# Contiguous blocks of x and weights in memory, and earlier additions of squares in phase one

**Profile.** The page is one execution under the profiler, slowest core; times in us unless marked ns, Lnnn a source line. Parts: engine busy times, 40 slices in busy tenths (PEclk is TensorE's granted clock), DMA queues, the critical chain, the costliest instruction groups (busy, mean ns, idle before and its releaser), DMA issues.

```text
span 748.3 us, 11955 instructions; the slowest of 8 cores (746.2 to 748.3 us)
## 1 busy us (share of the span) xinstructions
PE 703.1 (94%) x3209; PEld 322.4 (43%) x3271; DVE 493.5 (66%) x485; ACT 440.1 (59%) x664; POOL 373.4 (50%) x384
## 2 busy tenths in 40 slices
PE   7799999999897989999798999999999999999994
PEld 2344444444343434444343444444444444444463
DVE  0234446777676767869685758768485867768467
ACT  1244355546363635575368759485966949595653
POOL 9154766668484857849473160705225160604332
PEclk9999999999999999999899999999999999999998
DMA  8999218585659486946115061331507051341123
GB/s 119 175 174 183 69 57 140 139 161 129 165 93 218 105 196 131 246 86 182 43 53 187 1 181 45 127 99 57 170 1 226 1 168 59 110 116 46 67 113 114
DMA packets 38993, 88.91 MB, mean 119 GB/s; under 512 B 3600, under 2 KB 5648, under 8 KB 37136
## 3 DMA queue, kind: packets, MB, share of 16 engines
q1 hardware_dynamic: 31152, 67.17, 30.6%
q0 software_dynamic: 7776, 20.97, 18.1%
HBM read 75.55 MB, written 33.55 MB: 146 GB/s over the span
## 4 chain that ended last, share of the span: by engine, by line
PE 77%; issue 6%; DVE 6%; POOL 4%; DMA 4%; ACT 2%; DVEq 0%; ACTq 0%; POOLq 0%
PE b L783 39%; PE b L759 35%; DMA wdb<-wd 4%; DVE acc L594 2%; PE b L817 1%; POOL z L327 1%; POOL aa L317 1%; DVE zqs L598 1%; PE psm L792 1%; PE psq L794 1%; DVE zq L589 1%; ACT kab L452 0%; ACT aa L412 0%; DVE z L580 0%; DVE sg L552 0%
## 5 line engine op out<-in xcount | busy, mean ns | idle before, releaser
L317 POOL TENSOR_SCALAR aa<-aa 128x512 f32<-128x512 f32 x64 | 48.1, 752 | 115.3 <-ACT aa L412 111.8
L564 DVE TENSOR_TENSOR_SCAN z<-aa,carry,sg 128x512 f32<-128x512 f32 x48 | 65.9, 1373 | 58.8 <-POOL carry L324 37.5
L327 POOL TENSOR_TENSOR z<-z,xres 128x512 f32<-128x512 f32 x48 | 96.2, 2005 | 10.3 <-POOL carry L324 9.9
L783 PE MATMUL b<-kab,wob 128*128 128x512 bf16 x439 | 97.4, 379 | 0.5
L759 PE MATMUL b<-xbf,wgb 128*128 128x512 bf16 x370 | 93.0, 394 | 1.6 <-DMA wgb<-wg 1.3
L342 POOL TENSOR_TENSOR r<-r,y1a 128x512 f32<-128x512 f32 x32 | 37.2, 1183 | 114.9 <-DVE r L629 114.8
L552 DVE TENSOR_TENSOR sg<-sg,b 128x512 f32<-128x512 f32 x64 | 43.6, 681 | 73.4 <-ACT b L409 73.4
L759 PE MATMUL b<-xbf,wdb 128*128 128x512 bf16 x370 | 88.2, 379 | 2.7 <-DMA wdb<-wd 2.4
L759 PE MATMUL b<-xbf,wvb 128*128 128x512 bf16 x364 | 88.3, 381 | 0.6
L445 ACT ACTIVATE rl<-b 128x512 f32<-128x512 f32 x64 | 37.9, 593 | 75.2 <-PE b L783 62.6
L412 ACT ACTIVATE aa<-b,bpk_s 128x512 f32<-128x512 f32 x64 | 44.1, 688 | 50.3 <-PE b L759 49.0
(11 more groups left out here) (118 smaller groups left out, 1200.4 us busy)
## 6 DMA issues: line engine op xcount, KB each, us to landing
xres<-xt SPq DMA_DIRECT2D x64, 256.0 KB, 6.3
yt<-r SPq DMA_DIRECT2D x14, 1024.0 KB, 4.5
y1d<-z SPq DMA_DIRECT2D x12, 1024.0 KB, 6.0
z<-y1d SPq DMA_DIRECT2D x32, 256.5 KB, 6.9
y1a<-y1d SPq DMA_DIRECT2D x24, 256.5 KB, 7.7
xbf<-xt POOLq DMA_DIRECT2D x10, 512.0 KB, 11.1
wgb<-wg POOLq DMA_DIRECT2D x8, 256.0 KB, 35.4
wvb<-wv POOLq DMA_DIRECT2D x8, 256.0 KB, 36.6
```

The lines of the kernel that those rows point to most:

```text
L317: g.tensor_scalar(out=ring(aa, u, 2), in0=ring(aa, u, 2), scalar1=0.998, scalar2=0.001, op0=ALU.mult, op1=ALU.add).then_inc(s_aff, 1)
L327: g.tensor_tensor(out=zb, in0=zb, in1=ring(xres, u, 4), op=ALU.add).then_inc(s_z, 1)
L564: v.tensor_tensor_scan(out=zcols(t, k, k + 1), data0=ring(aa, u, 2), data1=ring(sg, u, 2), initial=carry[:, k:k + 1], op0=ALU.mult, op1=AL ...
L783: mm = p.matmul(out=bank[gidx % 6][:, :], lhsT=wt(w, k, kc), rhs=blk(rhs, kc), start=(kc == 0), stop=(kc == NB - 1))
```

**Old kernel.**

| | before |
|---|---|
| time, median of 3 runs | 750.74 us (749.88 to 752.46) |
| profiled execution | 749.86 us, span 748.3 us |
| TensorE matmul | 703.1 us busy (94%) |
| VectorE | 493.5 us (66%) |
| ScalarE | 440.1 us (59%) |
| GpSimd | 373.4 us (50%) |
| spans of the 8 cores | 746.2 to 748.3 us |
| granted TensorE clock of the slowest core, mean | 0.979 |

**Computes.**

```python
# x: [8, 4096, 1024] f32, all matrices 1024 x 1024
def attn(x):
    g, v, d = x @ Wg + bg, x @ Wv + bv, x @ Wd + bd
    a = 0.001 + 0.998 * sigmoid(d)
    return linear_scan(sigmoid(g) * tanh(v), a)      # h = a * h_prev + input, along the sequence
def ffn(x):
    x_prev = shift_by_one(x)
    xr, xk = mu_r * x + (1 - mu_r) * x_prev, mu_k * x + (1 - mu_k) * x_prev
    return sigmoid(xr @ W_r) * (square(relu(xk @ W_k)) @ W_v)
x = layernorm(x + attn(x))
x = layernorm(x + ffn(x))                            # eps 1e-5, no gain and no bias
```

**Modification.** In DRAM x lies as quarter tiles and every weight matrix as 8 blocks of 128 outputs, each one contiguous; before, a row of one partition held a whole tile or the whole matrix. GpSimd loads half a tile of x (1 MB in DRAM) in two transfers of 512 KB where it used one. In phase one the second and third additions of squares stand one slot earlier relative to STAT_AT, and of tiles 0 to 4 the first too; squares move up with them, and STAT_AT of tile 0 goes from 18 to 19. The additions in phase two stay where they were.

```diff
@@ -27,8 +27,8 @@
 END = NSLOT
 
 
-STAT_AT = {0: 18, 1: 25, 2: 31, 3: 37}
-STAT_AT.update({t: 8 * t + 11 for t in range(4, T)})
+STAT_AT = {0: 19, 1: 25, 2: 31, 3: 37, 4: 43}
+STAT_AT.update({t: 8 * t + 11 for t in range(5, T)})
 STAT_AT.update({T + t: NU + 8 * t + (11 if t < T - 2 else 10) for t in range(T - 1)})
 Q_STATS = {s: q for q, s in STAT_AT.items()}
 Q_FIRST = {s + 1: q for q, s in STAT_AT.items()}
@@ -44,16 +44,18 @@
 ADD2_AT = {}
 ADD3_AT = {}
 for t in range(T):
+    at = STAT_AT[t]
     free = STAT_AT[t - 1] + 1 if t else 0
+    squares = (4, 8, 15, 16) if t == 0 else (at - 5, at - 5, at - 4, at - 3) if t < 5 else (at - 8, at - 6, at - 3, at - 3)
     for k in range(4):
         SUM_AT.setdefault(max(free, UIDX[(t, 4 + k)] + 1), []).append((t, k))
-        SQ_AT.setdefault(max(free, UIDX[(t, 2 * k + 1)] + 2) if k < 2 else STAT_AT[t] - 5 + k, []).append((t, k))
+        SQ_AT.setdefault(squares[k], []).append((t, k))
         if t < LAST:
             SUM_AT.setdefault(NU + 8 * t + 8, []).append((T + t, k))
             SQ_AT.setdefault(NU + 8 * t + (7, 8, 9, 9)[k], []).append((T + t, k))
-    ADD1_AT[STAT_AT[t] - 3] = t
-    ADD2_AT[STAT_AT[t] - 1] = t
-    ADD3_AT[STAT_AT[t]] = t
+    ADD1_AT[at - 4 if t < 5 else at - 3] = t
+    ADD2_AT[at - 2] = t
+    ADD3_AT[at - 1] = t
     if t < LAST:
         ADD1_AT[NU + 8 * t + 8] = T + t
         ADD2_AT[STAT_AT[T + t] - 1] = T + t
@@ -77,13 +79,13 @@
 def build_nc():
     nc = bass.Bass("TRN2", target_bir_lowering=False)
 
-    xt = nc.dram_tensor("xt", [T, 128, NB * N], F32, kind="ExternalInput").ap()
-    wg_d = nc.dram_tensor("wg", [128, 8192], F32, kind="ExternalInput").ap()
...
+    xt = nc.dram_tensor("xt", [T, 4, 128, 2 * N], F32, kind="ExternalInput").ap()
+    wg_d = nc.dram_tensor("wg", [NB, 128, 1024], F32, kind="ExternalInput").ap()
...
     bpk_d = nc.dram_tensor("bpk", [128, 40], F32, kind="ExternalInput").ap()
     yt = nc.dram_tensor("yt", [T, 128, NB * N], F32, kind="ExternalOutput").ap()
     y1d = nc.dram_tensor("y1d", [128, NB * SEQ], F32, kind="Internal").ap()
@@ -225,7 +227,7 @@
                 t, k = UNITS[u]
                 if u >= 4:
                     sp.wait_ge(s_z, u - 3)
-                sp.dma_start(out=ring(xres, u, 4), in_=xt[t][:, k * N:(k + 1) * N]).then_inc(s_xres[u % 4], 16)
+                sp.dma_start(out=ring(xres, u, 4), in_=xt[t, k // 2][:, (k % 2) * N:(k % 2 + 1) * N]).then_inc(s_xres[u % 4], 16)
 
             def load_y1(t, k):
                 b, n = ZUSE[t]
@@ -291,21 +293,22 @@
                 if t >= 3:
                     last = UIDX[(t - 3, NB - 1)]
                     g.wait_ge(s_trio, 3 * last + 3)
-                g.dma_start(out=xin[t % 3][:, 4 * h * N:(4 * h + 4) * N],
-                            in_=xt[t][:, 4 * h * N:(4 * h + 4) * N]).then_inc(s_xbf[t % 3], 16)
+                for c in (2 * h, 2 * h + 1):
+                    g.dma_start(out=xin[t % 3][:, 2 * c * N:(2 * c + 2) * N],
+                                in_=xt[t, c]).then_inc(s_xbf[t % 3], 16)
 
             def load_wa(k):
                 cols = slice(k * 1024, (k + 1) * 1024)
-                g.dma_start(out=wgb[:, cols], in_=wg_d[:, cols]).then_inc(s_wa[k][0], 16)
-                g.dma_start(out=wvb[:, cols], in_=wv_d[:, cols]).then_inc(s_wa[k][1], 16)
-                g.dma_start(out=wdb[:, cols], in_=wd_d[:, cols]).then_inc(s_wa[k][2], 16)
+                g.dma_start(out=wgb[:, cols], in_=wg_d[k]).then_inc(s_wa[k][0], 16)
+                g.dma_start(out=wvb[:, cols], in_=wv_d[k]).then_inc(s_wa[k][1], 16)
+                g.dma_start(out=wdb[:, cols], in_=wd_d[k]).then_inc(s_wa[k][2], 16)
 
             load_x(0, 0)
             load_x(0, 1)
             load_wa(0)
             for c in range(4):
                 g.dma_start(out=xbf[1][:, 2 * c * N:2 * (c + 1) * N],
-                            in_=xt[1][:, 2 * c * N:2 * (c + 1) * N]).then_inc(s_x1[c], 16)
+                            in_=xt[1, c]).then_inc(s_x1[c], 16)
             for k in range(1, NB):
                 load_wa(k)
                 if k == 4:
@@ -365,14 +368,14 @@
                     of, c = W_AT[s]
                     cols_c = slice(c * 2048, (c + 1) * 2048)
                     if of == 0:
-                        g.dma_start(out=wrb[:, cols_c], in_=wr_d[:, cols_c]).then_inc(s_wr, 16)
+                        g.dma_start(out=wrb[:, cols_c].rearrange("p (k n) -> p k n", k=2), in_=wr_d[2 * c:2 * c + 2].rearrange("k p n -> p k n")).then_inc(s_wr, 16)
                     elif of == 1:
-                        g.dma_start(out=wob[:, cols_c], in_=wo_d[:, cols_c]).then_inc(s_wo, 16)
+                        g.dma_start(out=wob[:, cols_c].rearrange("p (k n) -> p k n", k=2), in_=wo_d[2 * c:2 * c + 2].rearrange("k p n -> p k n")).then_inc(s_wo, 16)
                     else:
                         if c == 0:
                             g.wait_ge(s_st[2][0], 16)
                             g.wait_ge(s_st[2][1], 16)
-                        g.dma_start(out=wkb[:, cols_c], in_=wk_d[:, cols_c]).then_inc(s_wk, 16)
+                        g.dma_start(out=wkb[:, cols_c].rearrange("p (k n) -> p k n", k=2), in_=wk_d[2 * c:2 * c + 2].rearrange("k p n -> p k n")).then_inc(s_wk, 16)
 
 
             def res_half(j):
@@ -739,7 +742,7 @@
                 t, k = UNITS[u]
                 b = 3 * (u % 2)
                 if t != 1:
-                    p.wait_ge(s_xbf[t % 3], 32 * (t // 3 + (t % 3 != 1)))
+                    p.wait_ge(s_xbf[t % 3], 64 * (t // 3 + (t % 3 != 1)))
                 elif k == 0:
                     for c in range(4):
                         p.wait_ge(s_x1[c], 16)
@@ -855,7 +858,7 @@
 def slab_lin(w):
     return np.ascontiguousarray(
         np.asarray(w, np.float32).reshape(8, 128, 8, 128)
-        .transpose(1, 2, 0, 3).reshape(128, 8192))
+        .transpose(2, 1, 0, 3).reshape(NB, 128, 1024))
 
 
 def kernel(L0_attn_x, L0_attn_Wg, L0_attn_bg, L0_attn_Wv, L0_attn_bv, L0_attn_Wd,
@@ -879,7 +882,7 @@
     for b in range(B):
         m = dict(shared)
         m["xt"] = np.ascontiguousarray(
-            x[b].reshape(T, N, NB, 128).transpose(0, 3, 2, 1)).reshape(T, 128, NB * N)
+            x[b].reshape(T, N, 4, 2, 128).transpose(0, 2, 4, 3, 1)).reshape(T, 4, 128, 2 * N)
         in_maps.append(m)
     res = run_bass_kernel_spmd(nc, in_maps, core_ids=list(range(B)))
     out = np.empty((B, SEQ, D), dtype=np.float32)
```

More of the change, by code:

```diff
@@ L78, in build_nc @@
     nc = bass.Bass("TRN2", target_bir_lowering=False)
-    xt = nc.dram_tensor("xt", [T, 128, NB * N], F32, kind="ExternalInput").ap()
-    wg_d = nc.dram_tensor("wg", [128, 8192], F32, kind="ExternalInput").ap()
[L82 to L86, removed]
+    xt = nc.dram_tensor("xt", [T, 4, 128, 2 * N], F32, kind="ExternalInput").ap()
+    wg_d = nc.dram_tensor("wg", [NB, 128, 1024], F32, kind="ExternalInput").ap()
+    wv_d = nc.dram_tensor("wv", [NB, 128, 1024], F32, kind="ExternalInput").ap()
+    wd_d = nc.dram_tensor("wd", [NB, 128, 1024], F32, kind="ExternalInput").ap()
+    wr_d = nc.dram_tensor("wr", [NB, 128, 1024], F32, kind="ExternalInput").ap()
+    wk_d = nc.dram_tensor("wk", [NB, 128, 1024], F32, kind="ExternalInput").ap()
+    wo_d = nc.dram_tensor("wvf", [NB, 128, 1024], F32, kind="ExternalInput").ap()
     bpk_d = nc.dram_tensor("bpk", [128, 40], F32, kind="ExternalInput").ap()
```

**Outcome.** The edit saved 3.5% of the run time.

The changed kernel takes 725.1 us (median of 4 runs, 724.18 to 725.35), and the kernel before, run on the same chip, 751.6 us: a ratio of 0.965 with an interval of 0.963 to 0.967, or 26.5 us less. The cores of one die at times run at a lower clock: one run of the second experiment in which they did so (781.7 us) is left out of its median, and in the last two experiments, where they did so in every run of every kernel, the spans of the slowest core of the other die are compared, for which the kernel before gives 748.0 us there.

What follows compares the result with a forecast made beforehand. The prediction took TensorE to set the pace in phase one, held back by waits for zqs and a lowered clock. Its sum was 750.7 - 18 (waits and clock) + 3 (bank waits) - 0.5 (layout) = 735 us, range 725 to 746.

Steps and rivals of the forecast that it cites:

- 18.1 us of waits, of which 13 go: TensorE's six waits for zqs in phase one: 13 of about 18 us were to be removed.
- one slot earlier leaves 0.7 of 3.5 us at tile 4: Tile 4's statistics: additions 5.2 us earlier, second delaying what follows about 1 us, zqs ending near 267.5, 0.7 us wait left.
- 5 of 8 us of clock come back: TensorE in phase one: lowered granted clock costs about 8 us, of which 5 were to be regained.
- VectorE's backlog gives back 3 us as bank waits: VectorE in phase one: products and scans pushed behind the additions were to give back some 3 us as bank waits.
- the layout brings 0 to 1 us: Loading stage: contiguous blocks may give 0 to 3 us, twice the x issues may take 1 back; counted 0 to 1.
- The rival of a slower outcome: GpSimd's x issues delay weights and z additions, VectorE's backlog becomes equal bank waits: 754 us; slower by over 0.3%: 0.04.

Runs made afterwards that it cites:

- the second experiment: The kernel before with the new slot tables and the old layout and transfers: 725.8 us against 751.4, ratio 0.966.
- the last two experiments: The kernel before with second and third additions of phase one one slot earlier: 721.4 us against 748.0; with only the second moved: 749.5 against 748.0.

**Why the prediction was right, and where its terms were off.**

The direction and the mechanism were right; 735 us was forecast, within 725 to 746, and 725.1 was measured, at the very edge of that range. A tenth of a microsecond less would have been outside, so that the time lies in the range is in part luck. The gain was 26.5 us and not 16, mainly because two terms, the waits removed and the clock given back, were each some 4.5 us too small.

**The cause.** TensorE, which sets the pace, stood idle at the statistics of every tile but the first because VectorE wrote zqs (the sum of squares) in the very slot whose end needs it. VectorE reaches a slot about when TensorE leaves it: at tile 4 TensorE was free at 266.8 us, and VectorE began the third addition at 266.93. One slot earlier, zqs is there or at most 1.3 us late. In the kernel before with nothing but the second and third addition moved up one slot, the slowest of the four compared cores took 721.4 us instead of 748.0, with waits for zqs of 3.9 to 4.1 us instead of some 22. With the third addition put back in the changed kernel (and one square a slot later) the waits were 23.1 to 26.7 us on the eight cores and the time 758.9 us. With the second addition alone moved up they were 22.5 us and the span 749.5 against 748.0. So the third addition's slot is the cause, shown from both sides.

**Step: 18.1 us of waits, of which 13 go.** The 18.1 us were counted to 400 us only. Tile 7's statistics lie in the first tile of phase two, at 412 us before, and there TensorE waited 3.1 us more. Over the whole run the waits were 22.0 us and became 4.5: 17.5 removed, not 13. Of the 4.5 more, 3.1 are tile 7's, and 1.4 are waits at the other tiles that fell further than counted.

**Step: one slot earlier leaves 0.7 of 3.5 us at tile 4.** It left none, for two reasons. The step let the second addition, moved up, delay what follows by 1 us. In the changed kernel it ran at 252.51 for 1.26 us, while ScalarE was still making the tanh that the next product needs, and that product began at 253.69, 0.16 us behind the tanh: it delayed next to nothing. And the third addition took 2.22 us in the trace before, where GpSimd added z (265.83 to 268.07 us) and then took its affine step at the same time. Moved, the same addition ran while GpSimd was only issuing transfers, and took 1.22 us. With the old durations of it and of the last addition, zqs would have been ready at 261.84 us by my estimate, 0.9 us after TensorE took it up, which is near the 0.7 that was forecast. The Trainium skill says in GPSIMD Engine Reference, section Key points, that GpSimd shares its SBUF interfaces with VectorE and contends with VectorE instructions that have two SBUF inputs. This pair of durations agrees with that; no run here isolates it.

**Step: 5 of 8 us of clock come back.** All 8 came back. The granted clock was 0.95 to 0.97 in the stretches from 150 to 370 us and is 1.00 after. It is 1.00 from 370 to 420 us too, where it was 0.97: 1.5 us more. The step kept 3 us of clock for the waits left over, and gave no reason for the size. They cost none: after waits of 1.03 and 1.32 us in the changed kernel the next eight matmuls took 1.89 us, while after 2.88, 3.52 and 4.73 us before they took 3.25, 3.29 and 3.62. Shortening a wait was therefore worth more than its own length. In TensorE: Matmul & The Clock Gate, section What's actually happening, the Trainium skill names two states of the clock, 1.2 and 2.4 GHz, set by how busy the array has been recently. The trace agrees: after the wait of 3.52 us the weight loads follow one another by 0.43 us, twice the usual 0.22, and from the ninth matmul on the usual pace is back.

**Step: VectorE's backlog gives back 3 us as bank waits** (TensorE waiting for a bank whose contents VectorE has yet to read). TensorE had 1.7 us of new waits: 1.5 for a bank, 0.2 for a scaling. Most of that is not the work of the moved additions. With the same slots and the old layout the two waits are 0.4 to 0.5 us together, so the backlog gave back some 0.5 us. The rest comes with the new layout, and only with the earlier squares and first additions beside it: with these put back the wait for the bank was 0 to 0.8 us. VectorE did the same 492 us of work, at 79% of the time from 170 to 330 us, and had room: between 120 us and the end of phase one its waits for ScalarE's tanh fell from 35.4 to 10.5 us.

**Step: the layout brings 0 to 1 us.** The sign was wrong: it costs some 3 us. The layout alone took 754.2 us against 751.4, and the first wdb matmul of tile 2 began at 104.5 to 108.0 us on the eight cores, as it had before (105.4 to 107.8): contiguous blocks did not speed up the loading. With the new slots in place the slowest core hides the loss (ratios 0.966 without the new layout, 0.965 with it). In the profiled run with the old layout the slowest cores were four with a granted clock of 0.987 to 0.990. The traces of the two kernels show the loss: with the new layout TensorE waits 4.0 to 4.5 us for zqs and 1.5 for a bank, with the old one 2.1 to 2.5 and 0.2 to 0.3, and the cores at a granted clock of 0.993 to 0.994 with the old layout took 717.3 to 718.6 us, where those of the changed kernel took 720.1 to 723.7 (the two traces come from separate comparisons).

The path runs through GpSimd. Twice as many transfers of x, at 0.57 to 0.65 us each, take 7.5 us more of its time. At one place four of them in a row hold it 2.25 us where two took 1.15, a scan of VectorE then waits 1.84 us for GpSimd's carry instead of 0.75, and TensorE 1.51 us for a bank instead of 0.26. With the third addition put back, a scan waited 2.17 us right behind four such issues, and TensorE's wait behind it was 4.91 us, where the kernel before, with two issues there, has 3.52. No run has the added issues without the contiguous blocks. The blocks also raise the packets of GpSimd's DMA queue from 7776 to 11328 for the same bytes, and what that costs is not shown.

**The sum, corrected.** Waits 17.5, clock 8.0 + 1.5, new waits -1.7: 25.3 us. The layout's loss has no term of its own, as it sits in the waits that are left. The two profiled spans differ by 748.3 - 723.7 = 24.6 us, and the start of tile 1's wkb matmuls in phase two by 25.3. TensorE's busy and idle time say the same: 703.1 - 693.8 = 9.3 us less matmul time, 15.3 us less idle.

**The rival of a slower outcome,** GpSimd's added issues and VectorE's backlog as bank waits, named two real effects and had both far too large. In the changed kernel the added issues cost TensorE some 3 us of waiting and the backlog some 0.5, against the 26.6 us that the moved additions gave alone.

**What to carry to other kernels.**

When a result is handed from one in-order engine to another by slots, look at how far the giver runs behind the taker: here about one slot, so that work "in the same slot" kept TensorE waiting 1.4 to 4.7 us at seven of eight tiles, and moving two additions by one slot was worth 3.6%. Count the waits to the end of the run, not to the end of the stage, and count for each long wait of TensorE the half-rate matmuls that follow it. With that slack, small delays on the way cost little: squares and first additions at their old places some 2 to 3 us, the added transfers of x some 3 us. When two kernels agree by their slowest core, compare the waits of all cores before you call a part of the change free.

**What the runs showed of the hardware that was not expected.**

- Idle time and clock: in phase one waits of 1.0 to 1.7 us at the statistics were followed by eight matmuls in 1.89 us, waits of 2.88 to 4.73 us by eight in 3.15 to 3.62 us. The length of the wait alone does not decide: in the loading stage of the changed kernel a wait of 2.47 us was followed by eight in 1.89 us, and one of 2.25 us, close behind others of 0.54 and 1.64, by eight in 3.45 us.
- The same 128x1024 addition on VectorE took 1.22 us or 2.22 us according to where it stood: 2.22 with GpSimd adding beside it for half of that time and doing its affine step for most of the rest, 1.22 with GpSimd issuing transfers.
- Whole 512 KB blocks in place of rows of 4 or 8 KB at a stride of 16 or 32 KB did not shorten the loading: 107.5 against 107.7 us to the same matmul. A transfer of x issued by GpSimd costs 0.57 to 0.65 us of GpSimd's own time, with 4 KB rows as with 8 KB, so halving the pieces doubles the cost. A transfer of phase two's weights, which now reads two blocks, takes 0.78 to 0.79 us of it, where it was 0.60 to 0.62. In DMA: Bandwidth & Descriptors, section SWDGE vs HWDGE vs iDMA, the Trainium skill says that for transfers issued from GpSimd a core of that engine computes the descriptors by program; the busy time of its transfer instructions agrees.
